# Graph attention on one core: VectorE writes weighed own rows into the PSUM bank, and TensorE adds the other rows to them

### What does this kernel compute?

```python
x = x + _L0_gnn_ref(layernorm_relu(x), adj, w_self, w_neigh)
H = layernorm_relu(x)
mask = A + jnp.eye(n) > 0
Wh = (H @ W).reshape(n, 4, 64)
sl, sr = einsum('nhd,hd->nh', Wh, a_l), einsum('nhd,hd->nh', Wh, a_r)
e = leaky_relu(sl[:, :, None] + sr.T[None], 0.2)
alpha = softmax(where(mask, e, -inf), axis=2)
x = x + elu(einsum('nhm,mhd->nhd', alpha, Wh).reshape(n, 256))
```

### What does the change do?

For slot 0 VectorE now writes the product of rows and weights straight into the PSUM bank; the rows of slot 1 it weighs in place as before, in an operation of their own. TensorE's identity product is done for slot 1 only and, as the edge products, adds to what the bank holds (`start=False`). The weights of all slots are normalised in one product instead of two, and the copy `direct_w` in PSUM is gone. The wait until the bank is free moves from TensorE to VectorE. Ahead of the stage four small matmuls write each bank once.

```diff
-    SORT, UPD, OH, ST, SCORE, MIX = 9, 4, 5, 4, 4, 4
+    SORT, UPD, OH, ST, SCORE, MIX = 9, 4, 5, 4, 4, 3
...
             def mix_direct(k, r):
                 t = pair_no(k, r)
                 pe.wait_ge(direct_weighed, t + 1)
-                if later_pair(k):
-                    pe.wait_ge(added, t - RING2 + 1)
                 both = p_mix[r][:].rearrange("p (a d) -> p a d", a=2)
-                for j in range(ROWS):
-                    nc.tensor.matmul(both, ident[:], G[r][:, :, j, 0:D], start=(j == 0), stop=False)
+                for j in range(1, ROWS):
+                    nc.tensor.matmul(both, ident[:], G[r][:, :, j, 0:D], start=False, stop=False,
+                                     skip_group_check=True)
...
                         last = nc.tensor.matmul(both[:, a], edges_to_rows(r, a, c), weighed_rows(k, r)[:, a + c], start=False,
-                                                stop=(a == 1 and c == CHUNKS - 1))
+                                                stop=False, skip_group_check=True)
...
             for _ in range(40):
                 nc.tensor.matmul(p_pack[:], pack_w[:, 0, :], pack_w[:, 0:4, :], start=True, stop=True)
+            pe.wait_ge(onehot_step, TILES * OH)
+            pe.wait_ge(map_copied, TILES)
+            pe.wait_ge(upd_step, TILES * UPD)
+            pe.wait_ge(row_copied, TILES)
+            for bank in p_mix:
+                nc.tensor.matmul(bank[:], pack_w[:, 0, :], pack_w[:, 0:4, :], start=True, stop=True).then_inc(banks_marked, 1)
             run_pairs(pe, (scatter, 0), (spread, 1), (mix_direct, 1), (mix_edges, 1))
...
             def weights(k, r):
                 dve.wait_ge(mix_step, pair_no(k, r) * MIX + 2)
-                nc.vector.tensor_tensor(pr[r][:, :, :, ROWS:CAND], pr[r][:, :, :, ROWS:CAND], each_slot(rden[r], EXTRA), ALU.mult
-                                        ).then_inc(mix_step, 1)
-                nc.vector.tensor_tensor(direct_w[r].rearrange("p a j h -> p a h j"), pr[r][:, :, :, 0:ROWS], each_slot(rden[r], ROWS),
-                                        ALU.mult
-                                        ).then_inc(mix_step, 1)
+                nc.vector.tensor_tensor(pr[r], pr[r], each_slot(rden[r], CAND), ALU.mult).then_inc(mix_step, 1)
+
+            def slot_weights(r, j):
+                return pr[r][:, :, :, j:j + 1].broadcast_to([P, 2, HEADS, DK])
+
+            def own_into_bank(k, r):
+                t = pair_no(k, r)
+                if not later_pair(k):
+                    dve.wait_ge(banks_marked, r + 1)
+                else:
+                    dve.wait_ge(added, t - RING2 + 1)
+                dve.wait_ge(mix_step, (t + 1) * MIX)
+                nc.vector.tensor_tensor(p_mix[r][:].rearrange("p (a h k) -> p a h k", a=2, h=HEADS),
+                                        G[r][:, :, 0, 0:D].rearrange("p a (h k) -> p a h k", h=HEADS), slot_weights(r, 0), ALU.mult)
 
             def weigh_direct(k, r):
-                dve.wait_ge(mix_step, (pair_no(k, r) + 1) * MIX)
-                rows_by_head = G[r][:, :, :, 0:D].rearrange("p a j d -> p (a j) d").rearrange("p n (h k) -> p n h k", h=HEADS)
-                w = direct_w[r].rearrange("p a j h -> p (a j) h").rearrange("p n (h o) -> p n h o", o=1
-                                                                            ).broadcast_to([P, 2 * ROWS, HEADS, DK])
-                nc.vector.tensor_tensor(rows_by_head, rows_by_head, w, ALU.mult).then_inc(direct_weighed, 1)
+                direct = G[r][:, :, 1, 0:D].rearrange("p a (h k) -> p a h k", h=HEADS)
+                nc.vector.tensor_tensor(direct, direct, slot_weights(r, 1), ALU.mult).then_inc(direct_weighed, 1)
...
-            run_pairs(dve, (place, 0), (sum_exps, 1), (score_direct, 0), (invert, 1), (add_x, 3), (weights, 1), (weigh_direct, 1),
+            run_pairs(dve, (place, 0), (sum_exps, 1), (score_direct, 0), (invert, 1), (add_x, 3), (weights, 1), (own_into_bank, 1),
+                (weigh_direct, 1),
                 (take_low, 3), (score_extra, 0), (select, 1), (leaky, 0), (collapse, 1),
                 (weigh_extra, 1), (highest, 0), (shift, 0))
```

More of the change, by code:

```diff
@@ L898, in products @@
                 last.then_inc(d_row, 1)
+                pe.wait_ge(d_row_copied, i + 1)
             each_dense_tile(pe, products)
@@ L907, in preln_gnn_gat_kernel @@
         mixed, low_step, res_ready, added = (sem(n) for n in ("mixed", "low_step", "res_ready", "added"))
+        banks_marked = sem("banks_marked")
         pair_no, later_pair, run_pairs = steps(RING2, PAIRS)
@@ L923, in preln_gnn_gat_kernel @@
         ew = [p_cnt[:, i * EDGES * HEADS:(i + 1) * EDGES * HEADS].rearrange("p (m h) -> p m h", m=EDGES) for i in range(RING2)]
-        EW_ALL = RING2 * EDGES * HEADS
-        direct_w = [p_cnt[:, EW_ALL + i * 2 * ROWS * HEADS:EW_ALL + (i + 1) * 2 * ROWS * HEADS
-                          ].rearrange("p (a j h) -> p a j h", a=2, j=ROWS) for i in range(RING2)]
         exp_low = mapT_all[:]
```

### What did one profiled run look like?

The page is one execution under the profiler, slowest core; times in us unless marked ns, Lnnn a source line. Parts: engine busy times, 40 slices in busy tenths (PEclk is TensorE's granted clock), DMA queues, the critical chain, the costliest instruction groups (busy, mean ns, idle before and its releaser), DMA issues.

```text
span 946.3 us, 14424 instructions
## 1 busy us (share of the span) xinstructions
PE 744.3 (79%) x3611; PEld 480.0 (51%) x3612; DVE 704.3 (74%) x2942; ACT 355.0 (38%) x1289; POOL 346.9 (37%) x417
## 2 busy tenths in 40 slices
PE   1276887778677877787887878787797899999997
PEld 1034555544455554454555445454465476666664
DVE  6766777767766777677676777777676589989897
ACT  1022344333433344334333443344335244444442
POOL 1013323232322223223322233223322777777770
PEclk9979899989998989999789998999898799999999
DMA  9999999999999999999999999999931456666662
GB/s 297 410 422 419 419 422 421 423 420 423 423 424 420 421 421 418 418 415 407 413 410 418 406 412 407 418 414 407 413 152 33 125 172 179 185 183 185 176 185 74
DMA packets 67700, 321.99 MB, mean 340 GB/s; under 512 B 12984, under 2 KB 46867, under 8 KB 51232
## 3 DMA queue, kind: packets, MB, share of 16 engines
q1 hardware_dynamic: 44160, 293.88, 76.2%
q0 software_dynamic: 13056, 17.43, 7.6%
q10 hardware_dynamic: 10400, 9.74, 3.1%
HBM read 306.09 MB, written 17.07 MB: 341 GB/s over the span
## 4 chain that ended last, share of the span: by engine, by line
DMA 62%; PE 16%; issue 7%; DVE 6%; POOL 5%; SPq 2%; ACT 1%; POOLq 0%; ACTq 0%; DVEq 0%
DMA big<-in_adj_dram 59%; PE p_pack L733 10%; POOL big L1007 5%; DMA big<-row_table,lists 2%; SPq L269 2%; PE p_u L1070 2%; DMA x_rows<-in_x_dram 1%; PE p_u L1063 1%; PE p_row L1070 1%; PE p_hT L1035 1%; DVE big L1211 1%; PE p_gT L1051 1%; DVE big L1228 1%; DVE big L1221 0%; PE p_row L718 0%
## 5 line engine op out<-in xcount | busy, mean ns | idle before, releaser
L733 PE MATMUL p_pack<-big,pack_w 128*128 128x512 fp8e5 x1024 | 290.4, 432 | 140.8 <-DMA big<-in_adj_dram 127.3
L322 POOL DMA_INDIRECT h0g<-h_table,nbr x192 | 191.5, 997 | 474.7 <-ACT nbr L565 398.8
L733 PEld LDWEIGHTS p_pack<-big,pack_w 128*128 128x128 fp8e5 x1024 | 99.8, 103 | 279.3 <-issue 192.1
L1007 POOL DMA_INDIRECT big<-row_table,lists x144 | 145.4, 1010 | 59.2 <-issue 41.9
L393 DVE MAX8 tops<-p_pack 128x8 f32<-128x256 f32 x128 | 48.9, 424 | 129.7 <-PE p_pack L733 129.4
L533 ACT ACTIVATE nbr<-keys 128x1 uint32<-128x1 f32 x64 | 13.0, 203 | 350.9 <-DVE keys L428 350.9
L692 PE MATMUL p_u<-wselfT,big 128*128 128x256 f32 x256 | 71.0, 402 | 0.0
L718 PE MATMUL p_row<-w_gat_and_heads,big 128*128 128x264 f32 x256 | 67.7, 387 | 0.6 <-ACT rows L609 0.6
L665 PEld LDWEIGHTS p_u<-beyond,mapT_all 128*128 128x128 f32 x256 | 49.5, 243 | 18.6 <-issue 8.3
L397 DVE FIND_INDEX8 found<-tops,p_pack 128x8 uint32<-128x256 f32 x128 | 52.6, 424 | 0.0
L692 PEld LDWEIGHTS p_u<-wselfT,big 128*128 128x128 f32 x256 | 49.1, 214 | 4.5
(11 more groups left out here) (170 smaller groups left out, 1428.9 us busy)
## 6 DMA issues: line engine op xcount, KB each, us to landing
big<-in_adj_dram SPq DMA_DIRECT2D x128, 2048.0 KB, 18.3
row_table<-rows ACTq DMA_DIRECT2D x64, 132.0 KB, 9.7
big<-row_table SPq DMA_DIRECT2D x32, 264.0 KB, 3.0
x_rows<-in_x_dram SPq DMA_DIRECT2D x8, 1024.0 KB, 12.8
out_dram<-big SPq DMA_DIRECT2D x24, 256.0 KB, 2.8
h0g<-h_table,nbr POOLq DMA_INDIRECT x192, 6.3
big<-row_table,lists POOLq DMA_INDIRECT x144, 3.2
out_dram<-wselfT SPq DMA_DIRECT2D x8, 256.0 KB, 3.2
```

Of the source, the lines that this page charges most:

```text
L322: nc.gpsimd.indirect_dma_start(out=h0g[r][:, j:j + 1], out_offset=None, in_=h0_dram[:, :], in_offset=bass.IndirectOffsetOnAxis(ap=nbr[r][: ...
L733: last = nc.tensor.matmul(p_pack[:], pack_w[:, block_no, :], low_bytes(n % HALVES)[:, i, :], start=(block_no == 0), stop=(block_no == BLOC ...
L1007: nc.gpsimd.indirect_dma_start(out=dst, out_offset=None, in_=row_dram[:, :], in_offset=bass.IndirectOffsetOnAxis(ap=lists[r][:, n:n + 1], ...
```

### How long did it take before?

| | before |
|---|---|
| median of 3 runs | 948.83 us (948.21 to 951.04) |
| the profiled execution's own time | 948.23 us |
| its span | 946.3 us |
| TensorE matmul busy (share of span) | 744.3 us (79%) |
| VectorE busy | 704.3 us (74%) |
| ScalarE busy | 355.0 us (38%) |
| GpSimd busy | 346.9 us (37%) |
| from 840 to 880 us: matmul, VectorE, ScalarE, GpSimd busy | 39.16, 37.67, 17.59, 30.55 us |
| granted TensorE clock, 840 to 880 us | 1.00 |
| first and last start of the stage's gathers (L1007) | 735.0 and 924.1 us |

### What did the forecast say?

GpSimd's gathers were taken to bound the attention stage at 5.85 us per pair. Nothing for their pace, 0.5 of TensorE's 2.7 us of waits and 3 x 0.05 us at the end took 948.8 to about 948.2 us, range 945.5 to 951.5.

### Did it help?

Slower: a run takes 0.81% more time than it did.

The kernel with the change takes 956.37 us (median of 9 runs, 951.81 to 967.42) against 948.83 us (median of 9, 946.15 to 951.04). The ratio is 1.0081 with a 95% interval of 1.0061 to 1.0102: slower by 0.8%, about 7.6 us. One of the nine executions, that of 967.42 us, was in a slower state and is left out of the ratio.

The account below looks back on a forecast made before the run.

Parts of the forecast that it names:

- GpSimd paces the stage, with VectorE 0.13 us behind it: Attention stage, per pair of tiles: GpSimd's 4.5 gathers of 1.30 us take 5.85 us, VectorE's fixed order 5.72 us.
- so this time becomes idle time: TensorE, per pair: the dropped identity product's time, near 0.9 us, turns into waiting for VectorE's weighed rows before the edge products.
- nothing for GpSimd's pace: Term of the sum for GpSimd's gathers in the attention stage: the change leaves their 5.85 us per pair as it is.
- VectorE's period: VectorE's order per pair in the attention stage: from 5.72 to between 5.6 and 5.75 us, still under GpSimd's 5.85.
- a row of 651 ns: VectorE operation over 512 elements touching PSUM, used to put the two new products at about 1.25 us, 0.05 more.
- The term of the merge: VectorE, per pair: weight products of 245 and 177 ns become one of about 265 ns, 0.15 us less.
- The end of the stage: Last three iterations, where VectorE alone sets the pace: counted as a gain of 3 x 0.05 us.
- The way to a slower kernel that was named: PSUM-writing product or its waits cost VectorE 0.3 us more per pair; period 6.0 us, near 953.5 us; chance of slower 0.21.

### Why was the prediction wrong?

The forecast was no measurable change, 948.2 us; the change measured 956.37 us. The main cause of the slowdown is TensorE's clock. With one identity product fewer, TensorE waits about 1 us per pair for VectorE's weighed rows before its edge products; at times its granted clock then falls, and a group of eight edge products (the products that add the extra neighbours' rows to the bank) takes about 3.5 us instead of 1.99. VectorE waits for what follows them (0.64 us at one such place in the trace), so such a group lengthens the stage. The change measured 1.0081 of the time before. With a product by zeros, which only gives TensorE its work back, it was 1.0030; and the kernel before, with nothing changed but one identity product left out (the own rows missing from the sum), was 1.0053. So the clock carries about 0.5 of the 0.8%; the other 0.3% is the rest of the change, in which the trace shows longer gathers and a longer order of VectorE. The eight executions of the changed kernel behind its ratio fit this: the four with a mean granted clock of 0.923 or more over the whole run took 951.8 to 956.1 us, the four with 0.919 or less 956.4 to 964.6 us.

- "GpSimd paces the stage, with VectorE 0.13 us behind it": this held. Before the change the idle time between its 144 gathers is 44.7 us, only 1.8 us more than 0.30 us between each two of them. It also means that a loss anywhere soon shows: VectorE and the loop through TensorE had almost no room.
- TensorE loses near 0.9 us per pair, "so this time becomes idle time", and no price was put on the idle time: this is the step that failed. The place of the idle time was right (in the trace from 750 to 920 us the waits for VectorE before the edge products of 14 pairs grew from 0.7 to 13.0 us). But the records show the granted clock at 0.83 in windows where it had been 1.00, and edge products of 3.50 us on the chain that ended last. Three such groups lie on that chain, each about 1.5 us over the 1.99 it has at full clock, 4.6 us in all; the two pairs of kernels that differ in TensorE's work alone measured 0.51% (the changed kernel against it with the product by zeros) and 0.53% (the kernel before against it with one identity product), 4.8 and 5.0 us. The full clock is 2.4 GHz and the lower one 1.2 GHz; eight edge products that take close to twice the time are what that ratio gives. The Trainium skill, "TensorE: Matmul & The Clock Gate", A second HAM failure mode: psum-queue depth-cycling, tells of a bf16 kernel in which TensorE idles briefly and often between groups of matmuls and its clock goes back and forth between half and full. The trace agrees in kind, with fp32 products and waits of 0.8 to 1.2 us before the edge products, though here the clock was down in the edge products of six of 32 pairs only.
- The gathers' pace was taken as untouched ("nothing for GpSimd's pace"). This failed too. 20 gathers were 1.07 to 1.47 us long instead of 1.00, 5.1 us in all, most of them begun while VectorE ran the own or the direct product, whose operands now both lie in SBUF. The Trainium skill, "SBUF — State Buffer", Who interferes with whom, states that a VectorE instruction with two SBUF inputs contends with a GpSimd instruction that reads SBUF; the trace agrees (1.45 us against 0.99 with weights from PSUM). The same section of the Trainium skill infers that `tensor_tensor` does not hold up DMAs that GpSimd issues; here it did (1.45 us), and the measurement decides. In the kernel before, moving only the small weight tensor to SBUF measured 1.0138. In the change this part is smaller. With the product by zeros the gathers were still long and the kernel at 1.0030, so long gathers and VectorE's order together cost about 0.3%, 2.8 us; in the one profiled execution of the changed kernel the gathers take 4.8 us more. With the weights in PSUM again the gathers were back at 1000 ns and the kernel was still at 1.0075, since TensorE's clock still fell and the second weight product took VectorE's period to 5.86 us. With the weights in PSUM and the product by zeros together it was 1.0019.
- VectorE's period was forecast at 5.6 to 5.75 us and is 5.80. The two products of 512 elements were put at 1.25 us by a row of 651 ns; twice that row is 1.30. They follow each other at 0.61 us and take 1.21 us until the next operation starts, against 1.14 for the one product before, so they cost 0.07 us and not 0.05. The merged weight product starts 0.36 us ahead of the own product where the two small ones took 0.37 together. The term of the merge was mis-sized: the own product waits for the end of the merged one, so almost nothing of the 0.15 us came back.
- The end of the stage was counted as 0.15 us shorter. From the last gather to the end it is 2.5 us longer (24.7 against 22.2 us): a slow group of edge products fell into it at 934.6 us.
- The way to a slower kernel that was named (VectorE 0.3 us longer per pair) was not the one that came: VectorE's period grew by 0.07 us.

What stays open is why the clock falls in these pairs and not in others. How the remaining 0.3% divides between long gathers and VectorE's order the intervals do not tell, and no run shortened the gathers without lengthening VectorE's order.

### What carries over to other kernels?

Where TensorE is nearly always busy and another engine's result is waited for in each turn, work taken off TensorE can cost time: put a price on the clock, from groups of the same trace at the lower clock, and try the mirror image (the same kernel with a product by zeros) before keeping it. And where GpSimd issues indirect DMAs at its full pace, look where the operands of VectorE's large products lie: moving a tensor of 64 values per partition from PSUM to SBUF cost 1.4%.

### What did the runs show of the hardware?

- A gather's instruction that starts while VectorE runs a product with both operands in SBUF ends about 0.87 us after that product ends, where its own 1.00 us would end sooner (0.86 to 0.88 us in every such case, for operations of 0.27, 0.69 and 1.22 us), so what is left of the product when the gather starts sets its length: up to 1.48 us behind 512 elements, up to 2.02 us behind 1024. A gather that starts just ahead of the product takes its 1.00 us. VectorE's product was not longer for it: 1.22 us in both.
- With an fp32 product by zeros over 512 columns per pair, TensorE kept its granted clock at 1.00 from 760 to 940 us. Without it the edge products waited about 1 us in nearly every pair, and the clock was below 1.00 in six windows of 10 us of the same stretch; eight edge products took 3.5 to 3.7 us there, and 1.99 at full clock.
